# Four chained graph layers: the last norm of the second thread, gamma folded into the output weights, last attention ordered by graph

### Which function is being tuned?

```python
x = _layernorm(x + L0(x, adj))                 # (adj @ x) @ weight + bias
x = _layernorm(x + L1(x, adj, adj))            # three gated steps (sigmoid, sigmoid, tanh)
x = _layernorm(x + L2(x))                      # 8-head attention, masked by adj
x = _layernorm(x + L3(x))                      # 8-head attention, then:
# inside L3, after softmax and the product with v:
o = o @ w_proj + b_proj
mu = jnp.mean(o, axis=-1, keepdims=True)
var = jnp.mean(jnp.square(o - mu), axis=-1, keepdims=True)
ln = (o - mu) * jax.lax.rsqrt(var + LN_EPS) * ln_gamma + ln_beta
return o + ln
```

### What does the change do?

Thread 1 alone: a new matrix g3 = w_proj x gamma (made on POOL from the centred o3, centred again on DVE, split into fp16 halves) and b_proj x gamma beside it; PE computes o x gamma with them into a bank of its own, in place of DVE's product with gamma. beta is centred too, so that o + x + beta + normed o has mean zero; ACT takes its squares in place of DVE's bn statistics, and DVE and ACT each scale half of the rows, with no mean to subtract. The two norms of a 128 x 512 half are then a POOL power of the sum of squares. Both threads: the units of the last attention are ordered by graph (all heads of row blocks 0 and 1, then of 2 and 3) in place of by heads; the output products are split into parts by which half of the input they need, and write other banks (LOW in place of HIGH); the product with w0 of the first layer is split in the same way, and the row of its bias is added after the opening product with x and not ahead of it. The two operations that prepare that row are put later in the order. ORDER is written anew for all five engines. No matmul without use is added; WARM_UP stays 44.

```diff
-MATS = ["adjT", "w0", "u3", "w4", "w3", "w5", "u5", "q2", "k2", "v2", "o2", "q3", "k3", "v3", "o3"]
+MATS = ["adjT", "w0", "u3", "w4", "w3", "w5", "u5", "q2", "k2", "v2", "o2", "q3", "k3", "v3", "o3", "g3"]
...
+LAST_MASKS = 2 + MI["o3"] + 1
...
+        def block_of(L, group, block):
+
+            return (block, group) if L == 0 else (2 * group + block % 2, block // 2)
+
         def unit(u):
 
-            half, place = divmod(u, GROUP)
-            return place // 2, half, place % 2
-
-        def heads_of(half, pair):
-
-            return [QUAD * half + 2 * pair + j for j in range(2)]
+            L, n = divmod(u, UNITS)
+            group, place = divmod(n, GROUP)
+            r, quad = block_of(L, group, place // 2)
+            return r, quad, place % 2, group, place // 2
...
+        def by_node_hi(bank, m, hi, j, k, start=False):
 
             for i in range(2):
-                o = bank[j][:, i * D:(i + 1) * D]
+                c = slice((2 * j + i) * P, (2 * j + i + 1) * P)
                 for n in range(2):
-                    nc.tensor.matmul(o, mean_of[:, :], row_parts[:, row, n, :], start=i == 0 and n == 0, stop=False, skip_group_check=True)
-                if x is not None:
-                    for part in x:
-                        nc.tensor.matmul(o, ident_ws[:, :], part[:, 2 * j + i, :], start=False, stop=False, skip_group_check=True)
+                    last = nc.tensor.matmul(bank[j][:, i * D:(i + 1) * D], hi[:, k, c], w(m)[n][:, k, :],
+                                            start=start and i == 0 and n == 0, stop=False, skip_group_check=True)
+            return last
+
+        def by_node_lo(bank, m, lo, j, k, stop):
+
+            for i in range(2):
+                c = slice((2 * j + i) * P, (2 * j + i + 1) * P)
+                last = nc.tensor.matmul(bank[j][:, i * D:(i + 1) * D], lo[:, k, c], w(m)[0][:, k, :],
+                                        start=False, stop=stop, skip_group_check=True)
+            return last
+
+        def add_rows(bank, j, row, start):
+
+            for i in range(2):
+                for n in range(2):
+                    nc.tensor.matmul(bank[j][:, i * D:(i + 1) * D], mean_of[:, :], row_parts[:, row, n, :],
+                                     start=start and i == 0 and n == 0, stop=False, skip_group_check=True)
+
+        def open_with_x(bank, j, x):
+
+            for i in range(2):
+                for n, part in enumerate(x):
+                    nc.tensor.matmul(bank[j][:, i * D:(i + 1) * D], ident_ws[:, :], part[:, 2 * j + i, :],
+                                     start=i == 0 and n == 0, stop=False, skip_group_check=True)
...
+            if k == 4 and part == 2:
+
+                pe.wait_ge(rows_lo, 1)
+                for j in range(2):
+                    add_rows(T.Y, j, 0, False)
+            if k == 4 and part < 2:
+
+                if part == 0:
                     weights(pe, "w0")
-                    pe.wait_ge(T.S["af_lo"], 2)
-                by_node(T.Y, "w0", (T.af_hi, T.af_lo), k - 4, opened=True).then_inc(T.S["fill_y"], 1)
+                for j in range(2):
+                    if j == 0:
+                        pe.wait_ge(T.S["af_hi"], part + 1)
+                    by_node_hi(T.Y, "w0", T.af_hi, j, part)
+            if k == 5 and part < 2:
+
+                for j in range(2):
+                    if j == 0:
+                        pe.wait_ge(T.S["af_lo"], part + 1)
+                    last = by_node_lo(T.Y, "w0", T.af_lo, j, part, part == KT - 1)
+                    if part == KT - 1:
+                        last.then_inc(T.S["fill_y"], 1)
...
+            if c == OUT0 + 1 and part < 2:
 
                 if part == 0:
-                    pe.wait_ge(rows_lo, 2)
-                    pe.wait_ge(T.S["on"], 2 * QUADS)
-                open_rows(T.HIGH, part, 1)
+                    pe.wait_ge(T.S["s_min"], 2 * UNITS * (L + 1))
+                    pe.wait_ge(T.S["of_lo"], 2 * L + 1)
+                    if L == 1:
+                        pe.wait_ge(rows_lo, 2)
+                else:
+                    v = TURNS * L + TURNS - 2
+                    by_act = v % TURNS in ACT_TURNS
+                    pe.wait_ge(T.S["pt_act" if by_act else "pt_dve"], turned(v + 1, by_act))
+                if L == 0:
+                    by_node_hi(T.LOW, wo_, T.q_hi, part, 0, start=True)
+                    by_node_lo(T.LOW, wo_, T.q_lo, part, 0, False)
+                else:
+                    add_rows(T.LOW, part, 1, True)
+                if L == 1 and part == 0:
+                    for t in range(KT):
+                        by_node_hi(T.LOW, wo_, T.q_hi, 0, t)
+                        last = by_node_lo(T.LOW, wo_, T.q_lo, 0, t, t == KT - 1)
+                    last.then_inc(T.S["o_fill"], 1)
+            if L == 1 and T.by_gamma and ((c == OUT0 + 4 and part == 1) or (c == OUT0 + 5 and part == 0)):
+
+                j = 0 if part == 1 else 1
+                if j == 0:
+                    weights(pe, "g3")
+                    pe.wait_ge(rows_lo, 3)
+                    v = TURNS * L + TURNS - 1
+                    by_act = v % TURNS in ACT_TURNS
+                    pe.wait_ge(T.S["pt_act" if by_act else "pt_dve"], turned(v + 1, by_act))
+                add_rows(T.HIGH, j, 2, True)
+                for t in range(KT):
+                    by_node_hi(T.HIGH, "g3", T.q_hi, j, t)
+                    last = by_node_lo(T.HIGH, "g3", T.q_lo, j, t, t == KT - 1)
+                last.then_inc(T.S["o_fill"], 1)
+            if c == OUT0 + 2 and part < 2:
+
+                if part == 0:
+                    pe.wait_ge(T.S["of_hi"], 2 * L + 2)
+                if L == 0:
+                    by_node_hi(T.LOW, wo_, T.q_hi, part, 1)
+                else:
+                    by_node_hi(T.LOW, wo_, T.q_hi, 1, part)
             if c in (OUT0 + 3, OUT0 + 4) and part == 0:
 
-                if c == OUT0 + 3:
+                j = c - OUT0 - 3
+                if j == 0:
                     pe.wait_ge(T.S["of_lo"], 2 * L + 2)
-                by_node(T.HIGH, wo_, OF, c - OUT0 - 3, opened=L == 1).then_inc(T.S["o_fill"], 1)
+                if L == 0:
+                    by_node_lo(T.LOW, wo_, T.q_lo, j, 1, True).then_inc(T.S["o_fill"], 1)
+                else:
+                    last = by_node_lo(T.LOW, wo_, T.q_lo, 1, j, j == KT - 1)
+                    if j == KT - 1:
+                        last.then_inc(T.S["o_fill"], 1)
...
+            if k == 2 * LAYER_SLOTS + 2 and part < 2 and T.by_gamma:
+
+                j = part
+                act.wait_ge(T.S["t_fin"], 2 * j + 2)
+                for i in range(2):
+                    r = 2 * j + i
+                    A(T.p_sb[:, j, i, :], T.tF[:, r, :], ACT.Square, scale=1.0 / math.sqrt(D), accum_out=T.sqf[:, r:r + 1]).then_inc(T.S["squares"], 1)
+            if k == 2 * LAYER_SLOTS + 3 and part < 2 and T.by_gamma:
+
+                r = 2 * part + 1
+                act.wait_ge(T.S["b_rs"], 4 + part + 1)
+                A(T.y_out[:, r, :], T.tF[:, r, :], ACT.Copy, scale=T.rsB[:, r:r + 1]).then_inc(T.S["last"], 1)
...
+        def centre(dve, turn_, rows, done):
+
+            n = len(rows)
+            for i, row in enumerate(rows):
+                V.bn_stats(st_c[:, turn_, i, :], row).then_inc(centred, 1)
+            dve.wait_ge(centred, done + n)
+            for i in range(n):
+                V.bn_aggr(mv_c[:, turn_, i, :], st_c[:, turn_, i, :]).then_inc(centred, 1)
+            dve.wait_ge(centred, done + 2 * n)
+            for i, row in enumerate(rows):
+                V.tensor_scalar(row, row, mv_c[:, turn_, i, 0:1], None, ALU.subtract).then_inc(centred, 1)
...
-                if part == 0:
+                if part == 0 and not T.by_gamma:
 
                     if T.by_squares:
                         dve.wait_ge(T.S["squares"], 2 * j + 2)
                     else:
-                        dve.wait_ge(T.S["o_fill"], 2 + j + 1)
-                    V.tensor_tensor(T.o_g[:, 2 * j:2 * j + 2, :], T.HIGH[j][:, :].rearrange("p (a b) -> p a b", a=2),
+                        dve.wait_ge(T.S["o_fill"], filled(T, "o", j))
+                    V.tensor_tensor(T.o_g[:, 2 * j:2 * j + 2, :], T.LOW[j][:, :].rearrange("p (a b) -> p a b", a=2),
                                     gam_r.unsqueeze(1).to_broadcast([P, 2, D]), ALU.mult).then_inc(T.S["gam"], 1)
                 if part == 1:
 
                     dve.wait_ge(T.S["b_rs"], 2 + j + 1)
                     dve.wait_ge(T.S["obe"], j + 1)
-                    dve.wait_ge(T.S["gam"], j + 1)
+                    if T.by_gamma:
+                        dve.wait_ge(T.S["o_fill"], filled(T, "g", j))
+                    else:
+                        dve.wait_ge(T.S["gam"], j + 1)
                     for r in mine:
-                        V.scalar_tensor_tensor(out=T.tF[:, r, :], in0=T.o_g[:, r, :], scalar=T.rsB[:, r:r + 1], in1=T.obe[:, r, :],
```

(80 more changed lines are left out.)

124 lines of the change are left out of this document (71 added, 53 removed).

### What did one profiled run look like?

The page is one execution under the profiler, slowest core; times in us unless marked ns, Lnnn a source line. Parts: engine busy times, 40 slices in busy tenths (PEclk is TensorE's granted clock), DMA queues, the critical chain, the costliest instruction groups (busy, mean ns, idle before and its releaser), DMA issues. The chain is left out here.

```text
span 262.0 us, 6051 instructions; the slowest of 8 cores (259.9 to 262.0 us)
## 1 busy us (share of the span) xinstructions
PE 239.1 (91%) x2196; PEld 160.8 (61%) x2196; DVE 206.2 (79%) x584; ACT 173.9 (66%) x462; POOL 49.9 (19%) x70
## 2 busy tenths in 40 slices
PE   6599999999999999999999999998999999999700
PEld 6488646446465544645566876986576687788500
DVE  0469786948555567785999999999799899997994
ACT  2347376767753566346489999994469999998310
POOL 1004714030120213123152000002027000001342
PEclk9689999999999999999999999999999999999985
DMA  5898000040212004000333300000142310000004
GB/s 116 255 324 303 29 1 0 20 64 20 60 23 60 0 14 69 0 1 3 125 117 120 124 4 3 3 1 4 63 160 78 126 61 4 3 3 4 0 0 160
DMA packets 18381, 16.51 MB, mean 63 GB/s; under 512 B 9904, under 2 KB 16176, under 8 KB 18224
## 3 DMA queue, kind: packets, MB, share of 16 engines
q1 hardware_dynamic: 18352, 16.14, 21.1%
HBM read 6.69 MB, written 1.05 MB: 30 GB/s over the span
## 5 line engine op out<-in xcount | busy, mean ns | idle before, releaser
L670 ACT ACTIVATE p_sb<-sp,s_min 128x256 f32<-128x256 f32 x128 | 63.4, 500 | 1.4 <-DVE s_min L918 1.3
L918 DVE CUSTOM_DVE_ANT_0 sp<-bank,neg_mask 128x256 f32<-128x256 f32 x128 | 47.4, 418 | 3.5 <-issue 2.5
L527 PE MATMUL bank<-ident,p_sb 128*128 128x128 f32 x256 | 34.8, 275 | 0.4 <-DVE pt L944 0.2
L527 PEld LDWEIGHTS bank<-ident,p_sb 128*128 128x128 f32 x256 | 28.8, 140 | 3.1 <-issue 1.2
L944 DVE COPY pt<-bank 128x512 f32<-128x512 f32 x40 | 26.5, 683 | 1.6 <-PE bank L527 1.3
L999 POOL TENSOR_TENSOR keep<-tz,hF 128x512 f32<-128x512 f32 x12 | 15.5, 1315 | 63.1 <-ACT tz L615 63.1
L266 PE MATMUL bank<-af_hi,W_hi 128*128 128x512 f16 x72 | 27.3, 379 | 0.0
L267 PE MATMUL bank<-af_hi,W_lo 128*128 128x512 f16 x72 | 27.3, 379 | 0.0
L670 ACT ACTIVATION_READ_ACCUMULATOR p_sb<-sp,s_min 128x1 f32 x128 | 24.6, 192 | 0.0
L497 PE MATMUL bank<-ks,qs 96*128 96x256 f16 x128 | 23.6, 274 | 1.0 <-DVE s_min L918 0.6
L259 PE MATMUL bank<-W_hi,xn_hi 128*128 128x256 f16 x64 | 18.6, 291 | 4.0 <-DVE W_lo L1139 4.0
(11 more groups left out here) (150 smaller groups left out, 555.7 us busy)
## 6 DMA issues: line engine op xcount, KB each, us to landing
raw_b<-in_weights SPq DMA_DIRECT2D x1, 2304.0 KB, 17.5
qs<-q_hi SPq DMA_DIRECT2D x16, 128.0 KB, 2.3
ks<-k_hi SPq DMA_DIRECT2D x16, 128.0 KB, 2.3
raw_a<-in_weights SPq DMA_DIRECT2D x3, 512.0 KB, 9.3
rows<-in_x SPq DMA_DIRECT2D x4, 256.0 KB, 7.9
raw_a<-in_weights SPq DMA_DIRECT2D x4, 256.0 KB, 7.6
qs<-q_lo SPq DMA_DIRECT2D x8, 128.0 KB, 2.4
ks<-k_lo SPq DMA_DIRECT2D x8, 128.0 KB, 2.3
```

The costliest lines, as they stand in the source:

```text
L527: last = nc.tensor.transpose(bank[:, i * P:(i + 1) * P], T.p_sb[:, u % 3, j, m * P:(m + 1) * P], ident[:, :])
L670: nc.scalar.activation(T.p_sb[:, u % 3, j, :], T.sp[:, u % 3, j, :], ACT.Exp, bias=T.s_min[:, u % 3, j:j + 1], scale=-1.0, accum_out=T.sum ...
L918: V.tensor_tensor_reduce(out=T.sp[:, u % 3, j, :], in0=T.SC[:, j * N:(j + 1) * N], in1=neg_mask[:, L, r % KT, :], scale=1.0 / (WS * WS), s ...
```

### What were the times without the change?

| | before |
|---|---|
| time, median of 3 runs | 264.65 us (263.51 to 264.97) |
| profiled execution, its own time | 263.82 us |
| its span, slowest core | 262.0 us (cores 259.9 to 262.0) |
| mean granted TensorE clock of the cores | 0.971 to 0.984 |
| PE busy | 239.1 us (91%), 2196 matmuls |
| DVE busy | 206.2 us (79%) |
| ACT busy | 173.9 us (66%) |
| POOL busy | 49.9 us (19%) |

### What did the forecast say?

PE was taken as full from the third slice to the 37th, with DVE's queue setting the end. Savings of 4.5 us at the end and 0.8 at the start took 264.65 less 5.3 to 259.35; predicted 259.3 us, range 256.8 to 262.3.

### Did it help?

Change in run time: -0.77%.

| | before | after |
|---|---|---|
| time, median | 263.68 us (263.13 to 265.60, 9 runs) | 261.93 us (261.47 to 286.03, 9 runs) |
| ratio | | 0.9923 [0.9898, 0.9948], 2.0 us less |
| profiled execution, span of its slowest core | 262.0 us | 260.8 us (cores 257.3 to 260.8) |
| PE busy, matmuls | 239.1 us, 2196 | 241.5 us, 2228 |
| DVE, ACT, POOL busy | 206.2, 173.9, 49.9 us | 209.1, 177.9, 52.7 us |

The change makes the kernel faster, by 0.8%; 5.3 us had been predicted. The ratio gives 2.0 us, the two medians differ by 1.75.

The account below looks back on a forecast made before the run.

Parts of the forecast that it names:

- a gain of 0.8 us for the start: At the start ACT no longer waits 1.6 us for the bias row; some 0.8 us reaches PE and carries through.
- The end: After thread 1's last attention: DVE loses about 4 us of work, PE gains 32 products; 4.5 us saved.
- The chain of steps: At the end: second output half near 246.5, gamma products near 250.0, combination to 250.9, squares and power, scaling near 253.5.
- DVE's remaining work: At the end, with thread 0's norms sharing DVE: some 12.7 us less 4 from 245, lasting to about 254.3.
- its rival: Last attention: PE stalls for stacked q and k in both threads, gamma products delay others; about 266 us; chance of slower 0.04.
- The middle: Preparing g3 costs DVE, ACT and POOL a few us where PE is the limit and they have room.

### Why the prediction had the direction right and the size wrong

**Main cause.** The change wins 4.8 us behind the last attention and loses about 3 us ahead of it: 2.2 us in the last attention and about 1.0 us before the first. That leaves 1.7 us by these stretches and 2.0 us by the ratio (0.9923), where 5.3 were predicted. The prediction counted nothing for the last attention and a gain of 0.8 us for the start.

**The end: the size right.** Forecast were 4.5 us. On all eight cores the path from the end of the last `on` (thread 1's last evacuation in attention) to the last computation fell from 14.34 to 9.49 us. The chain of steps was foreseen well: combination 6.5 us and last scaling 9.07 us after that `on`, measured 6.9 and 9.49 on core 2. But the 4.5 came from another step, that DVE's remaining work sets the end: "12.7 us less 4 from 245" was given as 254.3 and is 253.7, and DVE in fact stood idle 0.47 and 0.59 us ahead of its two last scalings, waiting for POOL's power. The chain sets the end, not DVE's queue, and that 4.5 lies so near 4.8 is in part luck. With gamma and the norm put back as before the path was 12.70 us, and the kernel 265.85 us against 264.54 for the kernel before. So 3.2 us come from moving the gamma product to PE and the statistics to ACT, and without them the change would have been a loss. The other 1.6 us belong to the output product that is split and runs early, the order by graph and the new orders, which were not parted; with the five old orders under the new norm the path was 11.85 us.

**The last attention: the step that failed most.** The prediction counted nothing for it and kept a wait there only as its rival: a stall for the second half of the stacked q and k, after four units. The attention became 2.2 us longer, but by other things.

About 0.8 us is a wait of PE. Thread 1's *first* score waited 0.39 to 1.95 us (1.1 in the median) for the low half of its keys. DVE's new order makes that half behind a copy and a unit's minima, where it stood ahead of them. Its copy by DMA then landed after 2.9 to 4.5 us in place of 2.3, and six or nine of its 144 packets started only after a 16 KB fetch of instructions. With this one operation a unit earlier on DVE, and PE's order untouched, the wait was gone on every core and the attention fell from 53.5 to 52.7 us. That the order costs the wait is shown by this; that the fetch is what held the copy is inferred from the packets' times. The kernel with this edit took 262.66 us in its one run, so a shorter time was not shown. Two other orders of PE, which put the score later, exchanged the wait for one on a minimum, and left the attention at 53.3 to 53.4 us.

The other 1.4 us (52.7 against 51.34) is read from the trace and not tried. It stands wholly behind PE's last product with v: from there to the end of `on` are 2.33 us against 0.91, since PE spreads the row sums' reciprocal (32 products, 1.08 us) behind the values now and did so ahead of them before. The rival's own wait does exist: with the five old orders beside the new code PE waited 1.6 us for the second stack after four units. The new orders have removed it.

**The start: wrong in sign.** The step was: ACT no longer waits 1.6 us for the bias row, 0.8 us of that reaches PE, and as PE is full afterwards the gain carries through. None of it could reach PE. In the kernel before ACT waited over 0.5 us for that row on two of eight cores alone (1.72 and 1.61 us), and there PE was idle for 0.09 and 0.00 us from its first weight product to the first transposition. What the change did instead was to cost about 1.0 us (130.8 against 129.8 us to the first masked minimum, one execution each, with cores over 3 us apart in either). PE now waits 0.43 to 1.50 us for thread 0's first normed rows and 0.68 us once more near 26 us, on every core; before, six of eight cores had neither.

The first wait is read as the price of the split of the product with w0: both of thread 0's banks now fill together, and the one that its norm needs first is full after 106 of PE's products in place of 96. On four cores DVE stood idle 0.69 to 1.07 us for it; on the other four DVE's own queue came last. The number is the same with the old orders put back (first minimum at 133.8 to 135.6 us) and with the low part of one weight later on DVE (ratio 0.9914, not to be told from 0.9923), which fits with neither having helped. No run took the split out, so what it costs is not measured. The second wait went away on all cores with POOL's sums moved later, where DVE's subtractions took 0.7 us in place of 1.6 and 1.2; but that kernel took 266.32 us against 264.54, as the late sums held up the next norm by 3.3 us.

**The middle: right.** Preparing g3 was to be hidden. With the preparation taken out, the way from the first norm to the first attention was 109.2 us, against 109.4 with it.

**The range.** The measured 261.93 us lies just inside it (256.8 to 262.3), near the end that left room for losses ahead of the last norm. The sum itself left none for them, and they took 3.2 of the 4.8 us won.

### What carries over to other kernels?

A change that rewrites the order of five engines is many changes: measure the stretches between a few landmarks on every core, and a small net gain shows itself as a large gain and the losses that pay for it. "The engine is full there" is no licence to carry an early gain through; check that the next inputs come earlier too, since a new order of a queue can put them later. When a product is split so that several banks fill together, the first of them is ready later: look at who waits for it. Where a copy by DMA feeds the bottleneck engine, leave it more slack than its usual landing time, or move its producer ahead of work that nobody waits for.

### What did the runs show of the hardware?

- A fetch of instructions seems able to delay a copy between on-chip buffers. One 16 KB packet of queue 8 took 0.9 to 1.8 us, and the last 6 or 9 of the copy's 144 packets started when it ended; the landing came 1.25 to 1.5 us after its end on all eight cores, 2.9 to 4.5 us after the issue in place of 2.3. With thread 1's first score put later the same holds on eight more cores (1.3 to 1.6 us after the fetch's end, 2.9 to 4.6 after the issue). The page counts only 18 such packets, 0.5% of the queues' time. The Trainium skill, "Advanced Engine Details and Errata", section "ISA Cache", states a cache line of 16 KB, 256 instructions; the trace's packets of 16,384 bytes agree with that size. That the fetch and the packets share one of the 16 DMA engines is inferred from their times; the records that were read don't name the engine. Nor do they show all of the hold: on cores 0 and 2 the fetch's packet is recorded from 1.9 and 2.1 us after the copy's issue, when the nine packets were already behind. With the keys' low half made earlier it was recorded 2.0 to 2.5 us after the issue, and no packet was late. So the recorded start of a fetch doesn't tell which copy it holds, and what does stays open.
- A short hole can cost twice. After its wait of 1.95 us core 2 had a granted clock of 0.50 (1.2 GHz) from 209 to 212 us and took 55.94 us for the attention; core 0, after 1.55 us, kept 1.00 and took 54.10. With thread 1's first score put behind its values, all cores waited 0.79 us for a minimum, and core 4 also 0.78 us for the copy, 1.4 us earlier; its granted clock was 0.65 from 209 to 212 us, and it took 55.78 us against 53.3 to 53.4 on the others.
- DVE's subtraction with both inputs in SBUF (`xn_lo`) took 1.62 and 1.16 us beside POOL's sums and 0.69 and 0.68 with the sums moved away; the same operation with one input in a bank (`af_lo`) took 0.68 between them, also beside a sum. The Trainium skill, "SBUF — State Buffer", section "Who interferes with whom", says that a DVE instruction with two SBUF inputs contends with a GpSimd instruction that reads SBUF, and that one with at most one SBUF input, outside the two-port modes, does not; the trace agrees in both halves.
